# Perceiver cross-attention block: key and query rows stacked eight partitions apart, six stacking DMAs per half of the heads, last key unit earlier

## What was changed

The six product rows of head dimension d move from partitions 6d..6d+5 to 8d+2..8d+7. Rows 0, 1 and 32 carry the three maximum rows, and the matmuls run over all 128 rows, so the unused rows are set to zero once, by VectorE, GpSimd and ScalarE. The rows of the maxima come from two groups of transposes and two copies. Each half's keys are stacked by six DMAs of eight heads in place of twelve of four, and the first "b" unit of the half waits for all six. The last key unit is placed before the last ten score and value units of the previous batch's second half, where it stood behind all of them.

```diff
-    QR = 6 * DH
-    KR = QR + 3
+    PARTS = 6
+    GAP = P // DH
+    ROW = 2
+    LOW = 32
...
-        kst = ab("kst", [KR, H, SK], BF16)
-        qst = ab("qst", [KR, H, T], BF16)
-        qb = ab("qb", [QR, H, SQ], BF16)
+        kst = ab("kst", [P, H, SK + SK % 2], BF16)
+        qst = ab("qst", [P, H, T], BF16)
+        qb = ab("qb", [P, H, SQ], BF16)
...
             for n, unit_ in enumerate(keys_):
                 if n < early:
                     order += scores[n * EARLY // early:(n + 1) * EARLY // early]
-                elif unit_ != ("k", NKP - 1):
+                else:
                     at = EARLY + 4 * (n - early)
                     order += scores[at:at + 4]
-                else:
-                    order += scores[EARLY + 4 * (n - early):]
                 order.append(unit_)
-            return order
+            return order + scores[EARLY + 4 * (len(keys_) - early):]
...
-                for a in range(2):
-                    for slot, part in enumerate((0, 0, 0, 1, 1, 2)):
-                        sp.dma_start(kst[slot:QR:6, g * HG + a * 4:g * HG + a * 4 + 4, :],
-                                     k_scr[part, g * P + a * 64:g * P + a * 64 + 64, :].rearrange("(h d) n -> d h n", d=DH)
-                                     ).then_inc(l_kst[2 * g + a], 16)
+                for slot, part in enumerate((0, 0, 0, 1, 1, 2)):
+                    sp.dma_start(kst[ROW + slot:P:GAP, g * HG:(g + 1) * HG, 0:SK],
+                                 k_scr[part, g * P:(g + 1) * P, :].rearrange("(h d) n -> d h n", d=DH)
+                                 ).then_inc(l_kst[g], 16)
...
                 pool.affine_select(out=m[:, :], in_=m[:, :], compare_op=ALU.not_equal, fill=1.0, base=0,
                                    pattern=[[-1, P]], channel_multiplier=1).then_inc(s_const, 1)
             pool.wait_ge(s_const, 4)
-            pool.memset(kst[QR:KR, 0, :], 1.0).then_inc(s_kones, 1)
-            pool.wait_ge(s_kones, 1)
+            pool.memset(kst[:, HG:H, :].rearrange("p h n -> p (h n)").bitcast(F32), 0.0).then_inc(s_kzero, 1)
+            pool.wait_ge(s_kzero, 2)
+            for r, n in ((0, ROW), (LOW, 1)):
+                pool.memset(kst[r:r + n, 0, :], 1.0).then_inc(s_kones, 1)
+            pool.wait_ge(s_kones, 2)
...
-                        act.activation(qst[QR:KR, n * HG:(n + 1) * HG, bass.ds(i * SQ, SQ)],
-                                       bank[0][:, 0:HG * SQ // 2].bitcast(BF16)[0:3, :]
-                                       .rearrange("p (h q) -> p h q", q=SQ), ACT.Copy).then_inc(s_mrow, 1)
+                        for r, m in ((0, ROW), (LOW, 1)):
+                            act.activation(qst[r:r + m, n * HG:(n + 1) * HG, bass.ds(i * SQ, SQ)],
+                                           bank[0][:, 0:HG * SQ // 2].bitcast(BF16)[r:r + m, :]
+                                           .rearrange("p (h q) -> p h q", q=SQ), ACT.Copy).then_inc(s_mrow, 1)
...
+            act.activation(qst[:, :, :].rearrange("p h t -> p (h t)").bitcast(F32).rearrange("p (a b) -> p a b", b=P),
+                           ident[:, :].unsqueeze(1).broadcast_to([P, H * T // 2 // P, P]), ACT.Copy, scale=0.0
+                           ).then_inc(s_qzero, 1)
...
                         if u == 0:
-                            pe.wait_ge(l_kst[2 * g], i * 96 + 96)
+                            if first:
+                                pe.wait_ge(l_kones, 32)
+                            pe.wait_ge(l_kst[g], i * 96 + 96)
                             pe.wait_ge(s_qb, i + 1)
-                        if u == FC * NPJ // 2:
-                            pe.wait_ge(l_kst[2 * g + 1], i * 96 + 96)
...
+                        rows_ = bank[0][:, 0:HG * SQ // 2].bitcast(BF16)
                         for j in range(NPJ):
-                            mm = pe.transpose(bank[0][:, 0:HG * SQ // 2].bitcast(BF16)[0:3, j * P:(j + 1) * P],
-                                              mpt[:, j, 0:3], identb[:, :])
+                            mm = pe.transpose(rows_[0:ROW, j * P:(j + 1) * P], mpt[:, j, 0:ROW], identb[:, :])
+                        for j in range(NPJ):
+                            mm = pe.transpose(rows_[LOW:LOW + 1, j * P:(j + 1) * P], mpt[:, j, ROW:ROW + 1],
+                                              identb[:, :])
...
+            dve.memset(kst[:, 0:HG, :].rearrange("p h n -> p (h n)").bitcast(F32), 0.0).then_inc(s_kzero, 1)
```

More of the change, by code:

```diff
@@ L49, in perceiver_kernel @@
     NKP = 2 * NC
-    QR = 6 * DH
-    KR = QR + 3
+    PARTS = 6
+    GAP = P // DH
+    ROW = 2
+    LOW = 32
+    assert ROW + PARTS == GAP and LOW % GAP == 0
     VW = DH + 1
@@ L231, in perceiver_kernel @@
         s_ones = sem("s_ones")
+        s_kzero = sem("s_kzero")
+        s_qzero = sem("s_qzero")
         s_kones = sem("s_kones")
@@ L271, in perceiver_kernel @@
         l_kw = [sem(f"l_kw{g}") for g in range(2)]
-        l_kst = [sem(f"l_kst{a}") for a in range(4)]
+        l_kst = [sem(f"l_kst{g}") for g in range(2)]
         s_v = sem("s_v")
@@ L1016, in _ @@
             sp.dma_start(bqc[:, :], bq.rearrange("(k p) -> p k", p=P), allow_slow_non_contiguous=True).then_inc(l_w, 16)
-            sp.wait_ge(s_kones, 1)
-            sp.dma_start(kst[QR:KR, 1:H, :], kst[QR:KR, 0:1, :].broadcast_to([KR - QR, H - 1, SK])
-                         ).then_inc(l_kones, 16)
             for n, vec in enumerate((bq, bv, bo, g0, b0, g1, b1)):
@@ L1039, in write_keys @@
                     if not first and c < NC:
-                        for a in range(2):
-                            sp.wait_ge(l_kst[2 * g + a], i * 96)
+                        sp.wait_ge(l_kst[g], i * 96)
                     if not g:
@@ L1051, in stack_keys @@
                     sp.wait_ge(s_pv, i * UB - (1 - g) * UG)
-                for a in range(2):
-                    for slot, part in enumerate((0, 0, 0, 1, 1, 2)):
-                        sp.dma_start(kst[slot:QR:6, g * HG + a * 4:g * HG + a * 4 + 4, :],
-                                     k_scr[part, g * P + a * 64:g * P + a * 64 + 64, :].rearrange("(h d) n -> d h n", d=DH)
-                                     ).then_inc(l_kst[2 * g + a], 16)
+                for slot, part in enumerate((0, 0, 0, 1, 1, 2)):
+                    sp.dma_start(kst[ROW + slot:P:GAP, g * HG:(g + 1) * HG, 0:SK],
+                                 k_scr[part, g * P:(g + 1) * P, :].rearrange("(h d) n -> d h n", d=DH)
+                                 ).then_inc(l_kst[g], 16)
+            sp.wait_ge(s_kzero, 2)
+            sp.wait_ge(s_kones, 2)
+            for r, n in ((0, ROW), (LOW, 1)):
+                sp.dma_start(kst[r:r + n, 1:H, 0:SK], kst[r:r + n, 0:1, 0:SK].broadcast_to([n, H - 1, SK])
+                             ).then_inc(l_kones, 16)
             sp.wait_ge(s_qparts, 1)
@@ L1063, in _ @@
             sp.wait_ge(l_qw, 48)
+            sp.wait_ge(s_qzero, 1)
             for slot, part in enumerate((0, 1, 2, 0, 1, 0)):
-                sp.dma_start(qst[slot:QR:6, :, :],
+                sp.dma_start(qst[ROW + slot:P:GAP, :, :],
                              q_scr[part].rearrange("(h d) t -> d h t", d=DH)).then_inc(l_qst, 16)
@@ L1095, in batch_queries @@
             def batch_queries(i):
-                pool.tensor_copy(qb[:, :, :], qst[0:QR, :, bass.ds(i * SQ, SQ)]).then_inc(s_qb, 1)
+                pool.tensor_copy(qb[:, :, :], qst[:, :, bass.ds(i * SQ, SQ)]).then_inc(s_qb, 1)
             def body(i, first):
@@ L1214, in body @@
                                            ).then_inc(s_ocp, 1)
+            act.wait_ge(s_const, 3)
+            act.activation(qst[:, :, :].rearrange("p h t -> p (h t)").bitcast(F32).rearrange("p (a b) -> p a b", b=P),
+                           ident[:, :].unsqueeze(1).broadcast_to([P, H * T // 2 // P, P]), ACT.Copy, scale=0.0
+                           ).then_inc(s_qzero, 1)
             act.wait_ge(l_wk, 32)
@@ L1270, in body @@
                             else:
-                                pe.wait_ge(s_mrow, 2 * i)
+                                pe.wait_ge(s_mrow, 4 * i)
                         for t in range(c * CH, min(KT, (c + 1) * CH)):
@@ L1334, in body @@
                                                qb[:, h, :],
-                                               kst[0:QR, h, key:key + w], start=True, stop=True)
+                                               kst[:, h, key:key + w], start=True, stop=True)
                         mm.then_inc(s_ms, 1)
@@ L1343, in body @@
                         else:
-                            pe.wait_ge(s_mrow, 2 * i + 1)
+                            pe.wait_ge(s_mrow, 4 * i + 2)
+                        rows_ = bank[0][:, 0:HG * SQ // 2].bitcast(BF16)
                         for j in range(NPJ):
-                            mm = pe.transpose(bank[0][:, 0:HG * SQ // 2].bitcast(BF16)[0:3, j * P:(j + 1) * P],
-                                              mpt[:, j, 0:3], identb[:, :])
```

(14 more changed lines are left out.)

## The program it belongs to

```python
Qp = Q @ Wq + bq
Kp = K @ Wk + bk                       # K: (8, 1601, 256)
Vp = Kp @ Wv + bv
scores = jnp.einsum('bhqd,bhkd->bhqk', Qh, Kh) / math.sqrt(dh)
attn = jax.nn.softmax(scores, axis=-1)
Oh = Qh + jnp.einsum('bhqk,bhkd->bhqd', attn, Vh)
...
x = x + xattn(layernorm(x), ctx)       # the part above
x = x + self_attention(layernorm(x))   # the tail, with the next line
x = x + mixture_of_experts(layernorm(x))
```

## The kernel as it stood

| | before |
|---|---|
| median of 3 runs | 662.92 us |
| profiled execution, time | 663.73 us |
| profiled execution, span | 661.6 us |
| TensorE busy (matmul) | 562.5 us, 85% |
| VectorE / ScalarE / GpSimd busy | 332.0 / 297.6 / 174.3 us |
| chain that ended last, TensorE / DMA / queue of SyncE | 35% / 19% / 13% |
| maxima matmuls (L1333), idle before them | 20.0 us, of which 19.6 us for the DMA into kst |
| DMA into kst | 192 issues of 200.1 KB, 5.3 us from issue to landing (median) |
| DMA into k_parts | 48 issues of 256.0 KB and 48 of 144.2 KB |

### Profiler output for the unedited kernel

The page is one execution under the profiler, slowest core; times in us unless marked ns, Lnnn a source line. Parts: engine busy times, 40 slices in busy tenths (PEclk is TensorE's granted clock), DMA queues, the critical chain, the costliest instruction groups (busy, mean ns, idle before and its releaser), DMA issues.

```text
span 661.6 us, 15329 instructions
## 1 busy us (share of the span) xinstructions
PE 562.5 (85%) x5429; PEld 407.6 (62%) x5429; DVE 332.0 (50%) x736; ACT 297.6 (45%) x578; POOL 174.3 (26%) x241
## 2 busy tenths in 40 slices
PE   2977899889989998998999899899988455499997
PEld 2654577567757766776776677578567324256665
DVE  2645554656556465655636555553661655322221
ACT  2412565546556554655655465565535121022222
POOL 2223313512431350243135024313620100401111
PEclk9966999999999999998999999999989575589999
DMA  8688636835962682586278259607820810268882
GB/s 227 136 229 215 148 89 180 217 67 173 223 149 84 187 217 57 173 223 149 89 187 218 50 173 223 149 0 188 221 54 1 261 57 0 82 215 293 292 293 81
DMA packets 67446, 103.77 MB, mean 157 GB/s; under 512 B 7616, under 2 KB 46257, under 8 KB 67424
## 3 DMA queue, kind: packets, MB, share of 16 engines
q1 hardware_dynamic: 53312, 88.79, 50.4%
q10 hardware_dynamic: 13296, 13.12, 7.1%
q0 software_dynamic: 816, 1.58, 0.7%
HBM read 77.86 MB, written 25.59 MB: 156 GB/s over the span
## 4 chain that ended last, share of the span: by engine, by line
PE 35%; DMA 19%; issue 15%; SPq 13%; DVE 8%; POOL 8%; ACT 3%; POOLq 0%; DVEq 0%; ACTq 0%
SPq L1054 10%; PE bank L1378 8%; DMA kst<-k_parts 8%; DMA k_parts<-kp 7%; POOL kp L1109 7%; PE bank L726 5%; PE bank L745 4%; PE bank L1362 4%; PE bank L1291 3%; PE bank L1333 3%; PE bank L1273 2%; SPq L1045 2%; DMA x_sb<-in_x 1%; DVE cxT_part L1472 1%; DVE res L1483 1%
## 5 line engine op out<-in xcount | busy, mean ns | idle before, releaser
L1496 DVE TENSOR_REDUCE mx<-bank 128x1 f32<-128x512 f32 x192 | 121.7, 686 | 83.3 <-PE bank L1333 83.0
L1198 ACT ACTIVATE prob<-bank 128x512 f32<-128x512 f32 (+1 forms) x208 | 115.1, 594 | 92.3 <-PE bank L1362 91.0
L1378 PE MATMUL bank<-prob,vaug 128*34 128x128 f32 (+1 forms) x1664 | 111.0, 278 | 0.0
L1109 POOL TENSOR_TENSOR kp<-res,kp 128x512 bf16<-128x512 f32 x64 | 59.3, 927 | 173.9 <-DVE kp L1490 172.7
L1378 PEld LDWEIGHTS bank<-prob,vaug 128*34 128x34 f32 (+1 forms) x1664 | 88.8, 113 | 15.8 <-issue 9.4
L1291 PE MATMUL bank<-cxT_part,wk_part 128*128 128x512 f32 (+1 forms) x384 | 94.2, 384 | 2.9 <-DVE res L1483 2.9
L1207 ACT ACTIVATE res<-bank 128x512 f32<-128x512 f32 (+1 forms) x104 | 61.3, 597 | 64.0 <-PE bank L1307 45.4
L1125 POOL TENSOR_TENSOR vaug<-res 128x256 f32<-128x256 f32 (+1 forms) x104 | 74.3, 728 | 53.4 <-ACT res L1207 53.4
L1304 PE MATMUL bank<-wkv_parts,cxT_part 128*128 128x512 f32 (+1 forms) x208 | 83.5, 431 | 2.0 <-DVE qtok L1552 2.0
L1483 DVE SCALAR_TENSOR_TENSOR res<-bank,bkc,kp 128x512 f32<-128x512 f32 x64 | 40.5, 632 | 86.0 <-ACT kp L1183 85.9
L1333 PE MATMUL bank<-kst,qb 96*64 96x512 bf16 (+1 forms) x512 | 65.5, 355 | 20.0 <-DMA kst<-k_parts 19.6
(11 more groups left out here) (183 smaller groups left out, 530.5 us busy)
## 6 DMA issues: line engine op xcount, KB each, us to landing
kst<-k_parts SPq DMA_DIRECT2D x192, 200.1 KB, 5.3
w_sb<-in_L_ffn_W SPq DMA_DIRECT2D x18, 1024.0 KB, 5.9
cx<-in_ctx ACTq DMA_DIRECT2D x24, 512.0 KB, 4.1
k_parts<-kp SPq DMA_DIRECT2D x48, 256.0 KB, 4.3
k_parts<-kp SPq DMA_DIRECT2D x48, 144.2 KB, 4.8
qst<-q_parts SPq DMA_DIRECT2D x6, 256.0 KB, 5.1
a_slots<-empty SPq DMA_DIRECT2D x1, 1419.0 KB, 12.0
x_slots<-empty SPq DMA_DIRECT2D x1, 1408.0 KB, 6.1
```

What stands on the lines that cost most here:

```text
L1109: pool.tensor_tensor(kp[2][:, g, c * CH * P:c * CH * P + w], res[:, k % RR, 0:w], kp[1][:, g, c * CH * P:c * CH * P + w], ALU.subtract).th ...
L1198: act.activation(prob[0:rows_, n % RP, :], bkS[n % 2][0:rows_, :], ACT.Exp).then_inc(s_exp, 1)
L1378: mm = pe.matmul(bkO[r:r + 2 * VW, (jj // 2) * P:(jj // 2 + 1) * P], vaug[0:keys(t), t, 2 * jj:2 * jj + 2, :].rearrange("p h v -> p (h v)" ...
L1496: dve.tensor_reduce(mx[:, g * NPJ + j, c:c + 1], bkX(n)[:, :], AX.X, ALU.max).then_inc(s_mx, 1)
```

## Expected

The prediction took the stacking of keys, bound by bytes on full DMA engines, to hold TensorE. Its terms, (4.0 + 0.7 - 0.6) x 8 = 33 us, less a little for the first batch, gave 694 us, range 656 to 708.

## Measured

Change in run time: +8.8%.

The changed kernel takes 722.04 us (median of 4 runs, 721.13 to 724.28) against 663.91 us for the kernel before in the same set: 1.088 times as long, with a 95% interval of 1.0837 to 1.0923. The profiled execution has a span of 718.9 us; before it was 661.6 us.

A forecast was written before the change was run, and what follows sets the result against it.

The forecast's parts named there:

- The stack is bound by bytes, and DMA engines are full: Stacking of keys holds TensorE; DMA engines full at 221 to 229 GB/s, so bytes and not issues set its time.
- Waiting for the whole half gives about 4.0 us a batch: First maxima unit of each half: new first-half stall of about 2.5 us, swallowed by the second; together about 4.0 us a batch.
- The second copy of maxima rows costs 0.5 to 0.9 us a batch: Behind the last unit, on the chain: 0.58 us more on ScalarE and some 0.3 us for four transposes.
- The early key unit gains little: Last key unit moved forward: its writes queue behind the first half's stack and no bytes are saved, so little gain.
- The zeroing at the start is mostly hidden: Zeroing of unused rows at the kernel's start: hides mostly behind the load of x; no size given.
- Fewer DMAs only save issuing, which the full engines hide: Stacking of keys: fewer DMAs save 3.8 us of issuing, hidden by the full DMA engines.
- Rows eight apart may raise the rate, I take 0.6 us a batch back: Stacking of keys: rows eight apart and aligned head offsets may raise its rate a little, saving 0.6 us a batch.

## Looking back

### Why the kernel became slower, and where the prediction fell short

The changed kernel takes 722.0 us against 663.9 us, 58 us more; 694 us (656 to 708) had been forecast. The main cause is that TensorE takes its units in a fixed order and now waits for all the keys of eight heads where it waited for four heads. In the kernel before, with only that wait changed and all twelve DMAs kept, the time went from 661.3 to 692.2 us, 31 us. The second cause is the stack itself, the DMAs that copy the keys into place, which became slower in two ways that I had not counted. With six DMAs of 400.2 KB in place of twelve of 200.1 KB the same kernel took 709.7 us, 17.5 us more. And the new layout, rows eight partitions apart with a head pitch of 1602 elements, cost 16.6 us beside rows six apart in the comparison with twelve DMAs (675.3 and 658.7 us; the zeroing at the start is in that). The second copy of the maxima rows cost 6.3 us when it was doubled in the kernel before, and the early key unit gave 2.6 us back.

The terms do not simply add: 31 + 17.5 + 6.3 - 2.6 is already 52 of the 58 us, which leaves about 6 us for the layout on top of large DMAs. From the other end it is the same: with twelve DMAs and the wait for four heads put back into the changed kernel, it took 684.8 us, so these two cost 37 us there and 48 us in the kernel before. Why they overlap was not found.

The rate of the stack at full DMA share shows both losses. It is the mean GB/s from 4 to 12 us after the first issue, over the twelve stacks of batches three to eight; the DMA share is 1.04 in all four cases:

| | rows six apart | rows eight apart |
|---|---|---|
| twelve DMAs of 200.1 KB | 222 (kernel before) | 205 |
| six DMAs of 400.2 KB | 208 | 197 (changed kernel) |

Point by point:

- "The stack is bound by bytes, and DMA engines are full": the engines are full (DMA share about 1.0 in both kernels), but the same bytes at the same share took longer, so bytes alone do not set its time.
- "Waiting for the whole half gives about 4.0 us a batch": the wait is the main cost, as said, and the size came out, 30.9 us over 8 batches, 3.9 us. The way there was in part another. The first half's stall is 3.1 us in the batch looked at, and not 2.5 (the lines of the kernel before give 13.76 us for a stack, which makes 3.2 us). As predicted it doesn't delay the second stack, which still starts 17.0 us after the first. But of the 4.0 us by which a batch grew, only 2.0 us are idle time of TensorE; in the other 1.9 us the same matmuls run longer, at a lower granted clock, a term that the prediction did not have. That the total fits so well is partly luck.
- "The second copy of maxima rows costs 0.5 to 0.9 us a batch": the total fits, 6.3 us, 0.8 us a batch. In the changed kernel ScalarE's two copies take 1.20 us in place of 0.58, and TensorE waits 0.81 us for them in place of 0.18. In the trace of the kernel before with the copy doubled, though, most batches are only 0.2 us longer; with the second copy left out, the layout of rows eight apart gains 0.6 us a batch.
- "The early key unit gains little": right, 2.6 us in all.
- "The zeroing at the start is mostly hidden": nothing speaks against it. The first stack is issued at 44.4 us in the changed kernel and at 45.0 us in the kernel before.
- "Fewer DMAs only save issuing, which the full engines hide": this step failed. The saved issuing is hidden, but the rate did not stay. At equal spacing, six apart, the stack ran at 208 GB/s in six DMAs and at 222 in twelve. From first issue to the freed matmul a half took 15.0 and 14.3 us in place of 13.6 and 13.8. The first loss also delays the second stack (18.35 us after the first, in place of 17.0), since the second stack follows the first's freed matmul by 3.3 to 3.4 us in the same batch of both kernels; so the batch pays for both halves.
- "Rows eight apart may raise the rate, I take 0.6 us a batch back": this step failed too, in sign. With twelve DMAs the stack ran at 205 GB/s eight apart and 222 six apart; with six DMAs at 197 and 208. The terms that the prediction had add up, as measured, to 30.9 + 6.3 - 2.6 = 34.6 us; the other 23.5 of the 58.1 us are left for the slower stack.

For the spacing a page of the Trainium skill has a rule: "SBUF — State Buffer", section "Door 1: The DMA port swizzle", ties the rate of a DMA to how many of 16 ports its partitions reach. By an estimate worked out from its map, sixteen rows six apart reach 13 or 14 ports, and eight apart only 8. For a DMA on 8 ports the page gives 189 to 196 GB/s at 1 MiB. The traces agree with the sign: eight apart is 5 to 8% slower at either size of DMA. They don't bear out the size, as 8 ports against 13 would suggest a far larger gap, and stretches with rows eight apart and small DMAs reached 218 GB/s. No run here varied the ports with all else held (the head pitch changed with the spacing), so this is a candidate and not the shown cause.

In the kernel before, TensorE's granted clock stays near 1.0 (2.4 GHz) in nearly all of the loop from the third batch on, with two dips. In the changed kernel, and in the kernel before that waits for the whole half, it falls to about 0.5 (1.2 GHz) around the end of the wait at the first half in each of the batches three to eight, for some 3 to 7 us. That wait, in which TensorE stands idle, is 2.7 to 4.3 us long. The two stretches behind the stall of 4.11 us in the changed kernel show a fall (the clock is the column before the DMA share):

```profile
260.00:262.00 2.00, 1.20 (x6) 0.62 (x8) 0.52 (x1) 0.00 (x0) 0.00 (x0) 0.60 1.06 361
262.00:264.00 2.00, 2.00 (x9) 1.19 (x6) 1.96 (x4) 0.00 (x0) 0.00 (x0) 0.55 0.31 95
```

Part of this is hidden, as TensorE still waits 1.74 us for the second half's keys in that batch. How much of the longer matmuls lies on the chain that sets the time was not separated.

### What to carry to other kernels

Where an engine takes its work in order, look first at the place and the grain of its waits: here they cost 31 us, and the size of the DMAs 17.5 us. Split a transfer that fills the DMA engines so that the first consumer can start on the first part, and keep the wait for the rest as late as possible. A new stall can cost more than its idle time: look at the granted clock of the stretches behind it. Saving DMA issues gained nothing here while the DMA engines were full, and the larger DMAs ran slower. When a layout of rows is changed, take the rate of the stretch before and after from the trace, since the share of busy DMA engines (1.0 in both) hides the loss.

### What was not expected of the hardware

- The same bytes between the same places moved slower in six DMAs of 400.2 KB (208 GB/s in the mean) than in twelve of 200.1 KB (222 GB/s), both with the DMA engines fully busy. Why was not found.
- Sixteen rows eight partitions apart were written slower than sixteen rows six apart: 205 against 222 GB/s with the small DMAs and 197 against 208 GB/s with the large ones. The head pitch (1602 in place of 1601 elements) changed with the spacing and was not tried alone.
- With only a wait made coarser, the same 3091 matmuls of five batches were busy 276.4 us in place of 266.7 us, at a mean granted clock of 0.95 in place of 0.99.
